# Cross-attention with two interleaved chains: the probability-value product with the values stationary, denominators from the exponentials, and a transpose back

### What does this kernel compute?

```python
def _mha_layer(q, k, v, Wq, bq, Wk, bk, Wv, bv, gamma, beta):
    Q = jax.nn.relu(q @ Wq + bq)
    K = jax.nn.relu(k @ Wk + bk)
    V = jax.nn.relu(v @ Wv + bv)
    ...
    scores = jnp.einsum('hbqd,hbkd->hbqk', Qh, Kh) / jnp.sqrt(jnp.float32(dh))
    key_mask = jnp.sign(jnp.abs(jnp.sum(k, axis=-1)))
    scores = jnp.where(key_mask[None, :, None, :] == 0.0, NEG, scores)
    attn = jax.nn.softmax(scores, axis=-1)
    query_mask = jnp.sign(jnp.abs(jnp.sum(q, axis=-1)))
    attn = attn * query_mask[None, :, :, None]
    out = jnp.einsum('hbqk,hbkd->hbqd', attn, Vh)
    out = out.transpose(1, 2, 0, 3).reshape(B, Sq, d)
    out = out + q
    return _layer_norm(out, gamma, beta)
...
x = _L0_xattn_ref(ctx_1024, x, L0_xattn_trans_W, L0_xattn_trans_b)
for i in range(3):
    enc = _mha_layer(q, k, v, ...)
    enc = jax.nn.leaky_relu(enc @ Wff[i] + bff[i], negative_slope=0.2) + enc
    q, k, v = (enc, enc, enc)
```

### Which lines change?

`mix` takes 64 columns of values as the stationary operand and streams 256 columns of transposed probabilities past it. The two heads of a pair write to the two halves of the PSUM partitions, and the result stands transposed: head columns on partitions, query rows along the free axis. ScalarE copies the first pair to SBUF and VectorE the second. A new step `back` transposes the result to query rows, four transposes of 128 by 128, and the new VectorE step `blend` does what the end of `mix` did. TensorE does `back` behind the next attention's `natural`; for chain a in layer 0 it stands ahead of it. The column of ones is gone: each exponential sums its row into `p_sum`, and the share of masked keys, whose count is known, is taken off with one more exponential. `stage_w`, `bv` and `bv_hi` now lie in `prob`.

```diff
...
-        BANK_MIX = 1
+        BANK_MIX = [1, 2]
+        BANK_ATT = 0
...
-                return dict(first=["spread"], keys=["center"], scores_a=["norm"], scores_rest=["norm_parts"],
+                back = dict(lead=["blend", "back"]) if (c, l) == (A, 0) else dict(lead=["blend"], back=["back"])
+                return dict(**back, first=["spread"], keys=["center"], scores_a=["norm"], scores_rest=["norm_parts"],
                             values_b=["feed"], turn_a=["leak"], **late), c, l, it
...
+                    if name == "natural":
+                        others("lead")
                     do(name, c, it, l)
+                    if name == "natural":
+                        others("back")
...
             def mix(c, it, l):
...
-                for s in range(ST):
-                    for j in TURN_ORDER:
-                        h = HEAD_OF_SLOT[j]
-                        if s == 0:
-                            pe.wait_ge((ptd_rd, pta_rd)[j % 2][c], nth(it, l, j // 2 + 1, 2))
-                        for b, (t, n) in enumerate(blocks):
-                            mm = pe.matmul(ps[c][:, BANK_MIX + s, h * VH:(h + 1) * VH], prob_t[c][0:n, j, b, s * P:(s + 1) * P],
-                                           v[c][0:n, b, h, :], start=b == 0, stop=b == len(blocks) - 1)
+                for m, slots in enumerate((TURN_ORDER[:2], TURN_ORDER[2:])):
+                    for b, (t, n) in enumerate(blocks):
+                        for j in slots:
+                            if b == 0:
+                                pe.wait_ge((ptd_rd, pta_rd)[j % 2][c], nth(it, l, j // 2 + 1, 2))
+                            rows = slice(DH * (j % 2), DH * (j % 2) + DH)
+                            mm = pe.matmul(ps[c][rows, BANK_MIX[m], 0:S], v[c][0:n, b, HEAD_OF_SLOT[j], :], prob_t[c][0:n, j, b, :],
+                                           start=b == 0, stop=b == len(blocks) - 1)
                     mm.then_inc(av_mm[c], 1)
+
+            def back(c, it, l):
+
+                for m in range(2):
+                    pe.wait_ge((atta_rd, attd_rd)[m][c], nth(it, l))
+                    for s in range(ST):
+                        mm = pe.transpose(bank2(c, BANK_ATT)[:, s, m * P:(m + 1) * P], att_t[c][:, m, s * P:(s + 1) * P], ident[:])
+                mm.then_inc(atn_mm[c], 1)
...
                     act.activation(prob[c][:, s, j, 0:n], bank2(c, 2 * s + j // 2)[:, j % 2, 0:n], ACT.Exp,
-                                   bias=nmax[c][:, s, j:j + 1]).then_inc(p_rd[c], 1)
+                                   bias=nmax[c][:, s, h:h + 1], accum_out=p_sum[c][:, s, h:h + 1]).then_inc(p_rd[c], 1)
...
             def values_b(c, it, l):
                 exps(c, it, l, 1)
+                act.activation(none_exp[c][:], nmax[c][:], ACT.Exp).then_inc(nexp_rd[c], 1)
...
+            def mix(c, it, l):
+                act.wait_ge(av_mm[c], nth(it, l, 1, 2))
+                act.activation(att_t[c][:, 0, :], ps[c][:, BANK_MIX[0], 0:S], ACT.Copy).then_inc(atta_rd[c], 1)
...
             def mix(c, it, l):
...
+                dve.scalar_tensor_tensor(p_kept[c][:], none_exp[c][:], masked[c][:], p_sum[c][:], ALU.mult, ALU.add).then_inc(kept_rd[c], 1)
+                dve.wait_ge(kept_rd[c], nth(it, l))
+                dve.reciprocal(rsum[c][:], p_kept[c][:]).then_inc(rsum_rd[c], 1)
+                dve.wait_ge(av_mm[c], nth(it, l, 2, 2))
+                dve.tensor_copy(att_t[c][:, 1, :], ps[c][:, BANK_MIX[1], 0:S]).then_inc(attd_rd[c], 1)
...
+            def blend(c, it, l):
+                by_half = dict(g=2, m=2)
 
                 def attended(s):
-                    dve.wait_ge(rscale_rd[c], nth(it, l, s + 1, ST))
-                    dve.tensor_tensor(att_h[:, s], mixed(s)[:, :, 0:DH], rscale[c][:, s].unsqueeze(2).broadcast_to([P, HEADS, DH]),
+                    dve.tensor_tensor(att[c][:, s, :].rearrange("p (g m d) -> p m g d", **by_half),
+                                      bank2(c, BANK_ATT)[:, s, :].rearrange("p (m g d) -> p m g d", **by_half),
+                                      rscale[c][:, s, :].rearrange("p (g m) -> p m g", **by_half).unsqueeze(3).broadcast_to([P, 2, 2, DH]),
                                       ALU.mult).then_inc(att_rd[c], 1)
...
-                denominators(0)
-                dve.wait_ge(keepq_rd[c], nth(it, l))
-                factors(0)
+                dve.wait_ge(rscale_rd[c], nth(it, l))
+                dve.wait_ge(atn_mm[c], nth(it, l))
                 attended(0)
+                attended(1)
                 add_input(0)
-                denominators(1)
                 stats(c, it, l, 0)
-                factors(1)
-                attended(1)
                 dve.wait_ge(bn_rd[c], nth(it, l, 1, ST))
                 add_input(1)
                 dve.bn_aggr(mv[c][:, 0, :], bn[c][:, 0, :]).then_inc(mv_rd[c], 1)
...
```

More of the change, by code:

```diff
@@ L54, in build_program @@
     CTX_PAD = T_CTX + T_CTX % 2
-    VH = DH + 1
     assert D == 2 * P and S == 2 * P and DH == 64 and batches % 2 == 0 and T_CTX < P
@@ L70, in sem2 @@
             return [sem(f"{name}_{c}") for c in "ab"]
-        stage_w = sb("stage_w", [P, 2, 4, D])
         wa_hi = sb("wa_hi", [P, 2 * DT, D], F32R)
@@ L86, in build_program @@
         half = sb("half", [P, ST])
-        bv = sb("bv", [P, LAYERS, D])
-        bv_hi = sb("bv_hi", [P, LAYERS, D], F32R)
         bv_split = sb("bv_split", [P, LAYERS, D], F32R)
@@ L124, in build_program @@
         kt = sb2("kt", [P, DT, S])
-        v = sb2("v", [P, ST, HEADS, VH])
+        v = sb2("v", [P, ST, HEADS, DH])
         nmax = sb2("nmax", [P, ST, HEADS])
+        none_exp = sb2("none_exp", [P, ST, HEADS])
+        masked = sb2("masked", [P, 1])
+        some_keep = sb2("some_keep", [P, 1])
+        p_sum = sb2("p_sum", [P, ST, HEADS])
+        p_kept = sb2("p_kept", [P, ST, HEADS])
         prob = sb2("prob", [P, ST, HEADS, S])
+        stage_w = prob[1][:]
+        bv = prob[0][:, 0, 0:LAYERS, :]
+        bv_hi = prob[0][:, 1, 0:LAYERS, :].bitcast(F32R)
         prob_t = sb2("prob_t", [P, HEADS, ST, S])
@@ L130, in build_program @@
         rscale = sb2("rscale", [P, ST, HEADS])
+        att_t = sb2("att_t", [P, 2, S])
         att = sb2("att", [P, ST, D])
@@ L163, in build_program @@
         sc_mm, pt_mm, av_mm, zt_mm, ff_mm = (sem2(s) for s in ("sc_mm", "pt_mm", "av_mm", "zt_mm", "ff_mm"))
+        atn_mm = sem2("atn_mm")
+        atta_rd, attd_rd, nexp_rd = (sem2(s) for s in ("atta_rd", "attd_rd", "nexp_rd"))
+        some_rd, masked_rd, kept_rd = (sem2(s) for s in ("some_rd", "masked_rd", "kept_rd"))
         al_e_rd, cw_rd, th_rd = (sem2(s) for s in ("al_e_rd", "cw_rd", "th_rd"))
@@ L172, in build_program @@
         keepq_rd, keepk_rd, row_rd, none_rd = (sem2(s) for s in ("keepq_rd", "keepk_rd", "row_rd", "none_rd"))
-        keepv_rd, vcol_rd, max_rd, ptd_rd = (sem2(s) for s in ("keepv_rd", "vcol_rd", "max_rd", "ptd_rd"))
+        keepv_rd, max_rd, ptd_rd = (sem2(s) for s in ("keepv_rd", "max_rd", "ptd_rd"))
         rsum_rd, rscale_rd, att_rd, res_rd, bn_rd = (sem2(s) for s in ("rsum_rd", "rscale_rd", "att_rd", "res_rd", "bn_rd"))
@@ L490, in mix @@
             def mix(c, it, l):
-                if l == 0:
-                    pe.wait_ge(vcol_rd[c], nth(it, l))
                 blocks = key_blocks(l)
-                for s in range(ST):
-                    for j in TURN_ORDER:
-                        h = HEAD_OF_SLOT[j]
-                        if s == 0:
-                            pe.wait_ge((ptd_rd, pta_rd)[j % 2][c], nth(it, l, j // 2 + 1, 2))
-                        for b, (t, n) in enumerate(blocks):
-                            mm = pe.matmul(ps[c][:, BANK_MIX + s, h * VH:(h + 1) * VH], prob_t[c][0:n, j, b, s * P:(s + 1) * P],
-                                           v[c][0:n, b, h, :], start=b == 0, stop=b == len(blocks) - 1)
-                    mm.then_inc(av_mm[c], 1)
+                for m, slots in enumerate((TURN_ORDER[:2], TURN_ORDER[2:])):
[6 more added lines that the diff above has]
+                                           start=b == 0, stop=b == len(blocks) - 1)
+                    mm.then_inc(av_mm[c], 1)
+            def back(c, it, l):
[4 more added lines that the diff above has]
+                mm.then_inc(atn_mm[c], 1)
             def norm(c, it, l):
@@ L521, in _ @@
                          scores_rest=scores_rest, scores_b=scores_b, turn_a=turn_a, turn_b=turn_b, mix=mix,
-                         norm=norm, feed=feed)
+                         back=back, norm=norm, feed=feed)
             pe.wait_ge(const_in, 64)
@@ L596, in exps @@
                         act.wait_ge(max_rd[c], nth(it, l, 2 * s + j // 2 + 1, 2 * ST))
+                    h = HEAD_OF_SLOT[j]
                     act.activation(prob[c][:, s, j, 0:n], bank2(c, 2 * s + j // 2)[:, j % 2, 0:n], ACT.Exp,
-                                   bias=nmax[c][:, s, j:j + 1]).then_inc(p_rd[c], 1)
```

(29 more changed lines are left out.)

### What did one profiled run look like?

One profiled execution on the slowest core, in us unless ns is written; L12 is line 12 of the kernel. 1 busy time (PEld: TensorE's weight loads), 2 busy tenths in 40 slices (PEclk: granted clock), 3 DMA queues, 4 the chain that ended last, 5 costly groups with the idle time before them and its releaser, 6 DMA issues.

```text
span 3280.7 us, 68107 instructions
## 1 busy us (share of the span) xinstructions
PE 3038.3 (93%) x23552; PEld 2717.8 (83%) x23552; DVE 2435.2 (74%) x7899; ACT 1886.8 (58%) x5569; POOL 1017.7 (31%) x1284
## 2 busy tenths in 40 slices
PE   5999999999999999999999999999999999999998
PEld 4888888888888888888888888888888888888887
DVE  5777777777777777777777777777777777777777
ACT  3556555555555555555555556555565555555554
POOL 1323333233332333332333223333322333233322
PEclk9999999999999999999999999999999999999999
DMA  2000000000000000000000000000000000000000
GB/s 70 14 9 14 17 17 17 9 9 17 17 17 9 9 17 17 17 12 9 14 17 17 17 9 9 17 17 17 10 10 14 17 17 12 9 14 17 17 7 7
DMA packets 62291, 49.26 MB, mean 15 GB/s; under 512 B 20450, under 2 KB 62114, under 8 KB 62116
## 3 DMA queue, kind: packets, MB, share of 16 engines
q1 hardware_dynamic: 62116, 47.69, 4.8%
HBM read 30.89 MB, written 16.78 MB: 15 GB/s over the span
## 4 chain that ended last, share of the span: by engine, by line
PE 48%; issue 18%; ACT 12%; DVE 11%; POOL 10%; DMA 0%; POOLq 0%; SPq 0%; DVEq 0%; ACTq 0%
PE ps_a L501 7%; PE ps_b L338 4%; PE ps_a L338 4%; PE ps_b L340 4%; PE ps_b L339 4%; PE ps_b L501 4%; PE ps_a L481 3%; PE ps_a L340 3%; PE ps_a L339 3%; POOL enc_lo_a L668 2%; PE ps_a L510 2%; ACT ln_t_a L620 2%; PE ps_b L454 2%; PE ps_b L481 2%; PE ps_b L510 2%
## 5 line engine op out<-in xcount | busy, mean ns | idle before, releaser
L501 PE MATMUL ps_b<-v_b,prob_t_b 128*128 128x65 f32 (+1 forms) x2560 | 315.9, 276 | 5.3 <-DVE prob_t_b L809 0.9
L501 PEld LDWEIGHTS ps_b<-v_b,prob_t_b 128*128 128x128 f32 (+1 forms) x2560 | 302.0, 192 | 19.3 <-DVE prob_t_b L809 13.9
L501 PE MATMUL ps_a<-v_a,prob_t_a 128*128 128x65 f32 (+1 forms) x2560 | 309.9, 276 | 0.0
L597 ACT ACTIVATE prob_a<-ps_a,nmax_a 128x256 f32<-128x256 f32 (+1 forms) x768 | 265.7, 429 | 68.7 <-DVE nmax_a L787 68.7
L501 PEld LDWEIGHTS ps_a<-v_a,prob_t_a 128*128 128x128 f32 (+1 forms) x2560 | 299.3, 192 | 7.2 <-issue 0.2
L597 ACT ACTIVATE prob_b<-ps_b,nmax_b 128x256 f32<-128x256 f32 (+1 forms) x768 | 262.5, 430 | 47.6 <-DVE nmax_b L787 47.6
L675 POOL TENSOR_TENSOR enc_t_a<-ff_a,ln_t_a 128x256 f32<-128x256 f32 x128 | 97.6, 780 | 517.8 <-DVE ff_a L891 517.8
L675 POOL TENSOR_TENSOR enc_t_b<-ff_b,ln_t_b 128x256 f32<-128x256 f32 x128 | 95.6, 765 | 494.1 <-DVE ff_b L891 494.1
L454 PE MATMUL ps_a<-kt_a,qt_a 64*128 64x256 f32 (+1 forms) x1536 | 215.1, 363 | 29.8 <-DVE kt_a L773 29.5
L787 DVE TENSOR_REDUCE nmax_a<-ps_a 128x2 f32<-128x512 f32 (+1 forms) x384 | 206.8, 559 | 35.7 <-PE ps_a L454 35.7
L787 DVE TENSOR_REDUCE nmax_b<-ps_b 128x2 f32<-128x512 f32 (+1 forms) x384 | 204.3, 560 | 35.7 <-PE ps_b L454 35.7
(11 more groups left out here) (232 smaller groups left out, 9559.8 us busy)
## 6 DMA issues: line engine op xcount, KB each, us to landing
xt_a<-in_x_t SPq DMA_DIRECT2D x32, 256.0 KB
xt_b<-in_x_t SPq DMA_DIRECT2D x32, 256.0 KB
out_t<-final_a SPq DMA_DIRECT2D x32, 256.0 KB, 2.2
out_t<-final_b SPq DMA_DIRECT2D x32, 256.0 KB, 2.2
stage_w<-in_w_qkvf SPq DMA_DIRECT2D x6, 512.0 KB, 4.2
ct_a<-in_ctx_t SPq DMA_DIRECT2D x32, 77.0 KB
cn_a<-in_ctx_n SPq DMA_DIRECT2D x32, 77.0 KB
ct_b<-in_ctx_t SPq DMA_DIRECT2D x32, 77.0 KB
```

Of the source, the lines that this page charges most:

```text
L501: mm = pe.matmul(ps[c][:, BANK_MIX + s, h * VH:(h + 1) * VH], prob_t[c][0:n, j, b, s * P:(s + 1) * P], v[c][0:n, b, h, :], start=b == 0, s ...
L597: act.activation(prob[c][:, s, j, 0:n], bank2(c, 2 * s + j // 2)[:, j % 2, 0:n], ACT.Exp, bias=nmax[c][:, s, j:j + 1]).then_inc(p_rd[c], 1)
```

### How long did it take before?

| what | value |
| --- | --- |
| median of three runs | 3265.23 us (3263.26 to 3268.01) |
| span of the profiled execution | 3280.7 us |
| TensorE matmul, busy | 3038.3 us (93%) |
| VectorE, busy | 2435.2 us (74%) |
| ScalarE, busy | 1886.8 us (58%) |
| GpSimd, busy | 1017.7 us (31%) |
| mean granted TensorE clock | 0.977 |
| chain that ended last | PE 48%, issue 18%, ACT 12%, DVE 11%, POOL 10% |

### What happened to the run time?

Slower: a run takes 2.2% more time than it did.

The changed kernel takes 3339.11 us (3334.51 to 3340.27), the kernel before in the same job 3265.52 us: a ratio of 1.0225 (95% interval 1.0211 to 1.024), 2.2% slower. The profiled executions span 3280.7 us before and 3332.7 us after.

The account below looks back on a forecast made before the run. TensorE was taken as busiest, its fixed order stopped by late results of other engines. Per attention 0.8 + 0.4 us lost against 0.7 gained: 0.5 slower, 128 times, 64 us, giving 3320 us, range 3230 to 3400.

Parts of the forecast that it names:

- The product falls from 3.69 to about 2.3 us if column halves overlap, and the transposes back cost 0.5: TensorE, attention of layers 1 and 2: product 1.4 us less, transposes 0.5 and copy waits about 0.2 back, some 0.7 gained.
- Blend starts behind the transposes back, the mask flag comes 1.0 us late, and the layer norm slips by 0.8 us in layers 1 and 2: VectorE: about 2.5 us of work starts behind the transposes back; mask-row product, with 0.7 us slack, waits; 0.8 us lost.
- The sum reads delay the second value block by 0.3 us and the feed-forward behind it: ScalarE: each of eight exponentials gets a 0.19 us sum read, partly hidden; 0.4 us lost per attention in the sum.
- Layer 0 is about even: Attention of layer 0: with half the matmuls to save, the change neither gains nor loses much.
- the prediction's own case for faster: Slack on TensorE takes up VectorE and ScalarE waits; 0.7 us stay, 128 times, about 3175 us; chance of faster 0.27.

### Why was the prediction right in its sign and size, and wrong in its reasons?

The prediction said slower, 3320 us in a range of 3230 to 3400; measured were 3339.11 us, 1.0225 of the kernel before. That the sign and the size came out is luck. It put the loss into layers 1 and 2, which became faster, and called layer 0 even, where all of the loss is.

**The main cause is a reload of VectorE's instructions at the jump back of the loop over rounds, which the change placed inside the work that TensorE waits for.** With eight one-column memsets put ahead of VectorE's program and every other step left as it is, the changed kernel takes 3227.95 us instead of 3339.11, 1.0% less than the kernel before (ratio 0.9897, 0.9862 to 0.9932). The instruction packets fall from 159 to 14, and with them goes the 2.7 us for which VectorE stood idle 29 times, each time with an instruction packet under way. Of the 111 us about 60 are there at full clock: where no time of it is at a granted clock of 0.50, the attention of chain a in layer 0, with the steps placed in it, takes 18.72 us a round instead of 20.78. The rest goes with the granted clock, 0.50 for 236 us of the trace before the shift and for 124 after it. Why it falls less often then is not shown.

The kernel before has the same idle time (76.6 us in all, 80.1 after), but behind VectorE's work on the product, ahead of a flag that nothing waits for at once. There the reload costs about half as much: shifted in the same way, so that it goes, the same attention takes 16.08 us at full clock instead of 17.20. Yet it is measured at 3273.51 us and gains nothing, while the time at a granted clock of 0.50 rises from 153 to 228 us: 75 us more at half speed, worth up to 37 us by estimate, against the 32 that 29 rounds gain. With neither kernel reloading, the changed one is the faster by measurement, 3227.95/3273.51 = 0.986. That goes with the clock: its mean was 0.979 to 0.989 against 0.964 to 0.969, and at full clock a round takes 98.7 us in the changed kernel and about 98.2 in the other. So the runs do not show that the change, freed of the reload, gains by its own steps.

The Trainium skill, page "Runtime: NRT & Kernel Launch", section "Instruction fetch mechanics", says that instructions come in blocks of 256, that most engines hold two blocks, and that a taken branch to a target outside them waits for a fetch. As an estimate by that rule, a round of VectorE, 323 records in the trace with its waits and register instructions, touches two blocks or three, as its start falls; that a shift of eight instructions ends every reload fits it. No run here shows the size or the borders of the blocks.

**"The product falls from 3.69 to about 2.3 us if column halves overlap, and the transposes back cost 0.5": right.** They took 2.12 and 0.60 us.

**"Blend starts behind the transposes back, the mask flag comes 1.0 us late, and the layer norm slips by 0.8 us in layers 1 and 2": this step failed.** The flag still came 0.27 us ahead of the product that reads it, because `blend` took 2.0 us to the flag and not 2.5 (the five operations of 0.42 us and an aggregate of 0.17 that the prediction adds up make 2.3) and because part of the delay was slack. TensorE's waits for the layer norm's input were 64.8 us in all, 56.8 before.

**"The sum reads delay the second value block by 0.3 us and the feed-forward behind it": half of it.** A read is 0.21 us long, and TensorE's wait grew by 17.6 us in all, about 0.18 us each in the 97 waits of either kernel (34.0 us before, 51.6 after). A delay of the feed-forward beyond this doesn't appear: the four stages of layers 1 and 2 became 2.21 us a round shorter, where the prediction had them 2 us longer (0.5 each). That is near the prediction's own case for faster, 0.7 us gained on TensorE and the waits taken up by slack.

**"Layer 0 is about even": this is the step that failed most and hid the cause.** Its two stages, the attentions of chains a and b with the steps placed in them, became 3.90 us a round longer (33.01 to 36.91). At full clock only that of chain a is longer, 20.78 us instead of 17.20. With the loop shifted, 2.1 us of it go, which is the reload, where the kernel before lost 1.1. Most of the rest is a second wait: the transposes back wait 2.1 us a round for ScalarE's copy of the first pair (64.7 us in all), where the prediction had about 0.2 for the copies. With that copy put first and nothing else changed the wait is gone, and at full clock a round is 1.13 us shorter; but the kernel takes 3339.16 us as before, with 357 us at a granted clock of 0.50 instead of 236.

The trace before held a sign of it: the idle time of 2.68 us marked "issue", 29 times, at the boundary where the change was about to put `blend` on the far side.

### What carries over to other kernels?

In a kernel with a hardware loop, look for idle time marked "issue" that comes once a repetition, together with packets on the instruction queue that grow with the repetitions. Here that was an engine reloading its loop; work that others wait for should stay away from the jump. Before a change to such a loop is judged, shift the loop's start by a few instructions: here eight memsets turned 2.2% slower into 1.0% faster. And set the time at the lower granted clock beside every such comparison: here it nearly doubled one gain and took back two others.

### What did the runs show of the hardware that was not expected?

- Eight instructions more ahead of the loop took VectorE from five instruction packets a round, one of them inside an idle time of 2.7 us at the jump, to none (159 packets to 14; 3339.11 to 3227.95 us).
- A wait of about 1.9 us on TensorE was followed in part of the rounds by a stretch at a granted clock of 0.50, so that a stage of 20.8 us took up to 25.7. In the shifted kernel before, a wait of 0.78 us was followed by one in every second round, and a stage took 18.7 us instead of 17.2; without the shift the same wait was followed by none.
- Fewer waits did not mean more time at full clock. With ScalarE's copy put first, a wait of 2.1 us a round went and the time at 0.50 rose from 236 to 357 us; in the kernel before, the shift took the reload away and it rose from 153 to 228 us. In the changed kernel the shift brought it from 236 to 124 us.
- An exponential with a sum read behind it lasts no longer itself (477 ns after, 479 before); the read is an instruction of its own of 210 ns, and successive exponentials start 449 ns apart instead of 356: a bit over half of the read is hidden.
